# Softmax row sums of an attention block: fold, invert and spread, instead of spread and invert

**Profile.** The page is one execution under the profiler, slowest core; times in us unless marked ns, Lnnn a source line. Parts: engine busy times, 40 slices in busy tenths (PEclk is TensorE's granted clock), DMA queues, the critical chain, the costliest instruction groups (busy, mean ns, idle before and its releaser), DMA issues. The chain is left out here.

```text
span 2792.1 us, 38561 instructions; the slowest of 8 cores (2766.6 to 2792.1 us)
## 1 busy us (share of the span) xinstructions
PE 2423.6 (87%) x11618; PEld 934.4 (33%) x11618; DVE 1834.7 (66%) x2605; ACT 1811.3 (65%) x1814; POOL 609.1 (22%) x555
## 2 busy tenths in 40 slices
PE   5999999999676989999829999999996777999986
PEld 2422222222133434444414222222222343444432
DVE  4666777777576968787537455555544868787773
ACT  1388898888655945545111999999995667556431
POOL 1100002333354012233611000000001610223344
PEclk9999999999897999999969999999999989999998
DMA  7644343544344201211265100000002431122112
GB/s 159 128 116 119 117 136 115 154 145 159 124 152 166 69 31 69 83 64 42 76 150 108 26 16 12 16 16 16 16 16 75 152 130 53 53 68 68 61 61 75
DMA packets 76582, 238.33 MB, mean 85 GB/s; under 512 B 8032, under 2 KB 16352, under 8 KB 76128
## 3 DMA queue, kind: packets, MB, share of 16 engines
q0 software_dynamic: 41696, 126.36, 15.7%
q1 hardware_dynamic: 34688, 109.51, 12.1%
HBM read 210.94 MB, written 42.21 MB: 91 GB/s over the span
## 5 line engine op out<-in xcount | busy, mean ns | idle before, releaser
L632 ACT ACTIVATE s_pt<-s_sc,s_bnd 128x1024 bf16<-128x1024 f32 x1024 | 1097.0, 1119 | 166.4 <-PE s_sc L386 139.6
L401 PE MATMUL s_avp<-s_pt,s_vsb 128*65 128x512 bf16 (+1 forms) x2048 | 629.7, 385 | 37.4 <-DVE s_ivfm L530 32.6
L955 PE MATMUL s_hp<-s_xqfm,s_w1g 128*128 128x512 bf16 x2048 | 470.2, 385 | 18.1 <-DVE s_sgb L1106 10.8
L990 PE MATMUL s_fps<-s_w2q,s_gact 128*128 128x512 fp8e4 x2048 | 462.1, 386 | 20.5 <-POOL s_gact L1229 11.4
L386 PE MATMUL s_sc<-s_qk 64*128 64x512 bf16 x2048 | 403.4, 390 | 28.5 <-ACT s_pt L632 22.3
L1189 ACT ACTIVATE s_gact<-s_hb,cb_sb,cw_sb 128x512 bf16<-128x512 bf16 x256 | 187.5, 803 | 303.7 <-DVE s_hb L1050 303.7
L345 PE MATMUL s_qkp<-s_xn,s_xqfm 128*128 128x512 bf16 x1024 | 380.6, 393 | 4.4 <-DVE s_bnd L475 4.3
L1229 POOL CAST s_gact<-s_yi 128x1024 bf16<-128x1024 int16 x128 | 181.7, 1446 | 678.8 <-DVE s_yi L1114 678.8
L990 PEld LDWEIGHTS s_fps<-s_w2q,s_gact 128*128 128x128 bf16 x2048 | 203.1, 99 | 271.4 <-issue 39.7
L955 PEld LDWEIGHTS s_hp<-s_xqfm,s_w1g 128*128 128x128 fp8e4 x2048 | 197.4, 99 | 251.6 <-issue 32.2
L401 PEld LDWEIGHTS s_avp<-s_pt,s_vsb 128*65 128x65 bf16 (+1 forms) x2048 | 211.8, 110 | 202.3 <-issue 104.0
(11 more groups left out here) (118 smaller groups left out, 2458.7 us busy)
## 6 DMA issues: line engine op xcount, KB each, us to landing
s_wst<-w_t POOLq DMA_DIRECT2D x64, 1024.0 KB, 6.7
s_w1g<-w1q SPq DMA_DIRECT2D x64, 512.0 KB, 3.3
s_wst<-x SPq DMA_DIRECT2D x32, 512.0 KB, 4.2
s_ivfm<-sums SPq DMA_DIRECT2D x128, 128.0 KB, 3.0
s_xb<-x SPq DMA_DIRECT2D x32, 512.0 KB, 3.8
x2scr<-s_xb SPq DMA_DIRECT2D x32, 512.0 KB, 2.6
s_x2b<-x2scr POOLq DMA_DIRECT2D x16, 1024.0 KB, 5.3
out<-s_x2b POOLq DMA_DIRECT2D x32, 512.0 KB, 3.8
```

What stands on the lines that cost most here:

```text
L401: t_.matmul(acc[0:rows, h * 512:(h + 1) * 512], vsb[:, v0:v1], exps(t)[:, h * 512:(h + 1) * 512], start=(kt == 0), stop=(kt == NT - 1)).th ...
L632: a.activation(exps(t), scp[t % 2][:], AF.Exp, bias=small(p, 13)).then_inc(ex)
L955: ins = t.matmul(hps[h][:, (c - 2 * h) * 512:(c - 2 * h + 1) * 512], w1g[:, w0:w0 + 128], xqfm[:, x0:x0 + 512], start=(dc == 0), stop=(dc ...
L990: ins = t.matmul(fps[:, f0:f0 + 512], gact[:, g0:g0 + 128], w2q[:, c * D + nb * 512:c * D + (nb + 1) * 512], start=(c == 0), stop=(c == HC ...
```

**Old kernel.**

- profiled execution: 2793.98 us (span of the slowest core 2792.1 us)
- TensorE busy: 2423.6 us, 87%
- VectorE busy: 1834.7 us, 66%
- ScalarE busy: 1811.3 us, 65%
- 550 to 620 us (attention, first sequence): PE 66.06, VectorE 53.34, ScalarE 63.79 us of 70
- 1640 to 1740 us (attention, second sequence): PE 97.77, VectorE 55.36, ScalarE 94.36 us of 100
- exponentials, first to last start: 125.6 to 2118.7 us, in two stretches
- DMA in 130 to 745 us / 1560 to 2120 us: 136 / 16 GB/s

**Computes.**

```python
# x: [16, 2048, 1024]; 16 heads of 64; hidden width 4096
x = x + layernorm(attention(layernorm(x)))
x = x + layernorm(ffn(layernorm(x)))
# attention, for each head:
scores = softmax(q @ k.T / 8)      # 2048 x 2048
att    = scores @ v                # 2048 x 64
# ffn: bit_linear(silu(depthwise_conv3(bit_linear(x, w1))), w2)
```

**Change tried.** The 512 sums of each head are moved by a DMA from their one partition to 128 partitions, 4 in each, into a new tile of 128x8; both heads are inverted there in one operation of 8 columns. The inverses are stored to DRAM and loaded from there, spread over 64 partitions for each head, by the same two loads as before. VectorE's inversion comes at step 5 of a block instead of 10, the scaling at step 13 instead of 10. The next `take` waits for the fold of the block before, no longer for its spread.

```diff
-            def move_sums(b):
+            def fold_sums(b):
                 sp.wait_ge(taken, 2 * b + 2)
+                if b >= 1:
+                    sp.wait_ge(parked, 16 * b)
                 for h in range(2):
-                    sp.dma_start(dr["sums"][b % 2, h:h + 1, :],
-                                 ivr[64 - h:65 - h, h * 512:(h + 1) * 512]).then_inc(parked, 16)
-                sp.wait_ge(parked, 32 * b + 32)
+                    sp.dma_start(few[:, 4 * h:4 * h + 4],
+                                 bass.AP(ivr, (64 - h) * S + h * 512, [[S, 1], [4, 128], [1, 4]])
+                                 ).then_inc(folded, 16)
+
+            def spread_inverse(b):
+                sp.wait_ge(inv, b + 1)
+                sp.dma_start(bass.AP(dr["sums"], b % 2 * 1024, [[4, 128], [512, 2], [1, 4]]),
+                             few[:].rearrange("p (h j) -> p h j", h=2)).then_inc(parked, 16)
+                sp.wait_ge(parked, 16 * b + 16)
                 if b >= 1:
-                    sp.wait_ge(nrm, 3 * b)
+                    sp.wait_ge(nrm, 2 * b)
                 for h in range(2):
                     sp.dma_start(ivr[64 * h:64 * h + 64, 1024:1536],
                                  bass.AP(dr["sums"], (b % 2 * 2 + h) * 512, [[0, 64], [1, 512]])
...
             def take(b):
                 if b >= 1:
-                    v.wait_ge(nrm, 3 * b)
-                    v.wait_ge(moved, 32 * b)
+                    v.wait_ge(nrm, 2 * b)
+                    v.wait_ge(folded, 32 * b)
...
             def invert(b):
-                v.wait_ge(moved, 32 * b + 32)
-                v.reciprocal(ivr[:, 1024:1536], ivr[:, 1024:1536]).then_inc(nrm)
+                v.wait_ge(folded, 32 * b + 32)
+                v.reciprocal(few[:], few[:]).then_inc(inv)
             def scale(b):
                 p, qb = b // 4, b % 4
-                v.wait_ge(nrm, 3 * b + 1)
+                v.wait_ge(moved, 32 * b + 32)
...
-            for t in range(0, T + 11):
+            for t in range(0, T + 14):
...
-                if t % 16 == 10 and t > 16:
+                if t % 16 == 5 and t > 16:
                     invert(t // 16 - 1)
+                if t % 16 == 13 and t > 16:
                     scale(t // 16 - 1)
```

More of the change, by code:

```diff
@@ L151, in _p3_attn @@
     xnd, tr, cp = sem("x_normed"), sem("x_transposed"), sem("x_copied")
-    parked, moved = sem("sums_parked"), sem("sums_spread")
+    folded, inv = sem("sums_folded"), sem("sums_inverted")
+    parked, moved = sem("inverse_parked"), sem("inverse_spread")
     ones_m = sem("ones_set")
@@ L182, in _p3_attn @@
         bnd = es.enter_context(nc.sbuf_tensor(f"s{s}_bnd", [128, 2 * 16], F32))
+        few = es.enter_context(nc.sbuf_tensor(f"s{s}_few", [128, 8], F32))
         sc0 = es.enter_context(nc.psum_tensor(f"s{s}_sc0", [128, 1024], F32))
@@ L256, in _ @@
             for b in range(32):
-                move_sums(b)
+                fold_sums(b)
+                spread_inverse(b)
         @blk.gpsimd
```

**Forecast.** The prediction took ScalarE's exponentials to set attention's pace, with VectorE's lateness reaching the path. Gains of 14 + 5 + 3 less a 6 us charge made 16 us, so 2781 us, range 2752 to 2812 us.

**After the run.** New time over old: 1.0143, so slower.

The changed kernel is slower: 2832.15 and 2841.51 us, a ratio of 1.0143 to the kernel before, 95% interval [1.0103, 1.0183].

A forecast was written before the change was run, and what follows sets the result against it.

The forecast's parts named there:

- Where the time would move: Both attention sequences: about 205 us of VectorE freed, nearly all beside ScalarE; only VectorE's lateness reaches the path.
- that case: First sequence: 16-byte pieces queue between weight packets, scaling missed by 2 us in most of 32 blocks; some 60 us lost, about 2835 us.
- The charge of 6 us for the longer chain: First sequence: three DMAs instead of two, two in 16-byte pieces; a miss at the late scaling stalls TensorE; 6 us lost.
- The gain of 14 us in the first sequence: First sequence's attention: VectorE less late for the copies that free the accumulator, for which TensorE waits; 14 us back.
- The gain of 5 us in the second sequence: Second sequence's attention: less of TensorE's 5.9 us wait for copies and ScalarE's 10.7 us for the softmax shift; 5 us back.
- The ends: Last block of each sequence: loses the 3.35 us reciprocal, gains a DMA of about 1.75 us; 3 us back for both.

**Why the forecast of 2781 us was wrong.**

The main cause of the slowdown is a wait. In the first sequence, beside 1 MB weight loads, the new chain (fold of the row sums, store of the inverses, load that spreads them) takes too long for the scaling at step 13 of a block. VectorE works in order, so it stands there, and with it the copies that free the accumulator, then TensorE and ScalarE. On the slowest core VectorE waited 98.7 us at the scaling in that stage, in 22 of the first 31 blocks, and TensorE 64.2 us for the copies, against 26.4 before. The attention of the first sequence rose from 614.0 to 661.3 us (medians over cores) while that of the second fell from 579.9 to 574.4 us. The chain is long mainly because its small pieces meet the weight traffic (fold and store move 4 numbers, 16 bytes, at a time): with pieces of 128 bytes, and all three transfers kept, that attention took 607.7 us and the kernel 2777.32. With the weight loads cut to an eighth and the pieces of 16 bytes kept it took 580.5 us. And with transfers as slow as in the changed kernel, but the scaling moved behind the next copies, it took 585.7 us and the kernel 2759.21, a ratio of 0.9874 [0.9855, 0.9893].

The forecast was a sum of three gains (14, 5 and 3 us) and a charge (6 us). Point by point:

- *Where the time would move.* Right: it put the risk in the first sequence, named 16-byte pieces that queue between weight packets and a scaling that comes just ahead of the copies, and gave that case 2835 us. The kernel took 2832.15 and 2841.51. But the forecast didn't believe in that case: its range ended at 2812 us. And that the number came out so near is in part luck. The case put the loss at some 60 us and the gains at 22; the runs showed a loss of 84 and gains of 42.5 in the two attention stages (37 and 5.5).
- *The charge of 6 us for the longer chain.* This is the step that failed. With the long reciprocal cut to 8 columns (which leaves most sums uninverted) and the old two transfers kept, the first sequence's attention took 576.9 us; with the new chain it took 661.3. So the chain, at its new places in VectorE's order, cost 84 us there, not 6. The forecast named what the load lost beside the weight loads (3.8 us instead of 2.9) and the 68.4 us that VectorE already waited for it, and then set 6 us without working them out; that small pieces take longer there was left to the unlikely case. From the inversion at step 5 to the scaling at step 13 there are 8 steps, some 9 us at ScalarE's 1.12 us a step (an estimate). In the second sequence store and load take 2.1 and 2.9 us of that. Beside the weight loads they took 3.2 and 5.4 by their medians, which leaves next to nothing, and in the block that was followed the store alone held the load back for 8.39 us. The waits at the scaling reached 11.2 us in a single block.
- *The gain of 14 us in the first sequence.* Right in sign, too small: cutting only the reciprocal's columns took 37 us off the first sequence's attention (614.0 to 576.9) and the kernel to 2740.44 us, a ratio of 0.9804 [0.9775, 0.9832]. The forecast counted TensorE's own wait for the copies, 26.7 us of the 32.6, and took about half. What carries the price is the idle time of the engine that sets the pace, whatever it waits for: ScalarE's, ahead of the exponentials of that stage, was 74.2 us before and 29.4 without the long reciprocal, on the slowest cores; the stage took 45.2 us less there. The granted clock rose from 0.96 and 0.97 to 1.00 in the two stretches of 100 us compared; how much of the gain is the clock's wasn't separated. The kernel before showed the size of it: the second sequence ran the same steps in 579.9 us, 34 us less than the first.
- *The gain of 5 us in the second sequence.* Right: 5.5 us, and ScalarE's 10.7 us of waiting for the softmax shift were gone.
- *The ends.* Too large: the last block of the second sequence, from the end of its copies to the end of its scaling, took 11.8 us before and 10.9 after; that of the first, beside weight loads, 11.7 before and 12.1 after. That is 0.5 us back for both instead of 3, from one core of each trace.

The two large errors have opposite signs. Freed VectorE time was worth 37 us in the first sequence and the chain cost 84, and the difference, 47 us, is what that sequence lost.

A long wait cost something more behind it. In the block of the changed kernel that was followed, TensorE stood for 8.03 us; its granted clock fell to 0.50 (1.2 GHz), and stayed there until about 578.5 us, some 5 us after the work began again. In that time a group of two matmuls took 1.02 to 1.19 us instead of 0.59, and ScalarE idled 0.82 and 0.99 us ahead of the next exponentials, on top of its 8.97 us. The Trainium skill, in "TensorE: Matmul & The Clock Gate", section "Part 1: The HAM clock gate", says that the array runs at 1.2 GHz after it was idle and at 2.4 GHz only once it has been busy; this trace agrees.

On small pieces between partitions of SBUF the runs add a condition. The Trainium skill, in "DMA: Bandwidth & Descriptors", section "Why small descriptors are slow (HBM only)", says that transfers from SBUF to SBUF don't suffer the penalty of small descriptors; its example is a transfer of 1 MB in packets of 128 bytes. The fold is such a transfer, but of 2 KB. With no weight traffic the two sizes of piece nearly agree, 2.0 us with 16 bytes and 1.7 with 128. Beside the weight loads they don't: 4.4 against 3.0 us. The same page, under "Queues, rings and completion order", says that a DMA engine takes turns between its queues, a packet at a time; the fold's 4.4 us beside full weight loads and 2.1 beside small ones fit that, but no run here shows the order of single packets.

What stays open: with pieces of 128 bytes the first sequence's attention was still 30.8 us longer than with the reciprocal shortened alone (607.7 against 576.9), and the scaling still waited 61.8 us in it, on the slowest core. How much of that is the third transfer and how much the new places of inversion and scaling wasn't separated. Nor is it shown why the store of the inverses took 3.2 us beside the small weight loads as well, against 2.1 us in the second sequence.

**What to carry to other kernels.**

When an engine that works in order gets its data through a chain of DMAs, compare the chain's time beside the traffic of that very stage with the steps that the order leaves it, and look at what stands behind the wait in the queue: here the same slow transfers cost 76 us more with the wait ahead of the accumulator's copies than behind them (661.3 against 585.7 us). Small pieces are cheap in a quiet stage and dear beside bulk loads, so take the price from the stage with the traffic. Price freed time by the idle time of the engine that sets the pace, every cause counted, and see whether the waits also lower TensorE's clock.

**What the runs showed of the hardware.**

- The same load of 128 KB landed in 5.4 us when a store in 16-byte pieces went ahead of it and in 3.3 us when the pieces were 128 bytes, beside weight loads of the same size.
- Issuing a load of the spread could stall in single blocks: the two loads of the block that was followed took the sync queue 2.79 us, and one load up to 2.27 us, at a median of 0.48 us over the whole run, which is that of the kernel before.
- The reciprocal took 3.35 us for 128 x 512 numbers, 0.53 us for 16 x 64 and 0.19 us for 128 x 8: in these three it goes with the columns and not with the count of numbers, and the fold onto 16 partitions gave up only a third of a microsecond.
